# First layer of network one: exponentials without a row maximum, and transposed attention from a loaded adjT

**Profiler page.** How to read it: one execution, slowest core, us unless ns; L and a number is a source line. 1 busy time by engine, 2 the same in 40 slices (tenths; PEclk the granted TensorE clock), 3 DMA queues, 4 the chain that set the end, 5 groups by cost and what they waited for, 6 DMA issues and landing times.

```text
span 1748.0 us, 37398 instructions
## 1 busy us (share of the span) xinstructions
PE 1721.0 (98%) x11776; PEld 1709.8 (98%) x11776; DVE 1435.3 (82%) x3939; ACT 1023.0 (59%) x2158; POOL 734.9 (42%) x933
## 2 busy tenths in 40 slices
PE   7999999999999999999999999999999999999996
PEld 7999999999999999999999999999999999999996
DVE  6888888888888888888878888888888888888886
ACT  5565555556555655565655566656565655656564
POOL 4655566555656555668712221222212122211222
PEclk9999999999999999999999999999999999999998
DMA  5110111111111101121222101222011220212210
GB/s 203 44 59 30 60 48 60 42 32 58 51 57 53 49 30 60 51 97 43 72 64 64 61 29 45 66 63 66 24 50 61 66 63 24 66 45 66 63 42 19
DMA packets 82103, 98.16 MB, mean 56 GB/s; under 512 B 5152, under 2 KB 80416, under 8 KB 82080
## 3 DMA queue, kind: packets, MB, share of 16 engines
q1 hardware_dynamic: 82080, 97.87, 17.5%
HBM read 72.69 MB, written 25.17 MB: 56 GB/s over the span
## 4 chain that ended last, share of the span: by engine, by line
PE 96%; POOL 1%; ACT 1%; DVE 1%; issue 1%; DMA 1%; SPq 0%; ACTq 0%; DVEq 0%; POOLq 0%
PE n_ps_w L71 11%; PE n_ps_w L81 11%; PE n_ps_w L76 11%; PE n_ps_wh L71 8%; PE n_ps_wh L76 8%; PE n_ps_wh L1030 8%; PE n_ps_ctx L76 4%; PE n_ps_ctx L81 4%; PE n_ps_lin L76 4%; PE n_ps_lin L81 4%; PE n_ps_lin L71 4%; PE n_ps_ctx L71 4%; PE n_ps_u L1051 3%; PE n_ps_u L1052 3%; PE n_ps_u L357 3%; PE n_ps_u L1053 3%
## 5 line engine op out<-in xcount | busy, mean ns | idle before, releaser
L548 POOL TENSOR_TENSOR n_proj_lo<-n_proj,n_proj_hi 128x384 fp32r<-128x384 f32 x256 | 260.7, 1021 | 62.0 <-ACT n_proj_hi L471 61.8
L1215 POOL TENSOR_TENSOR n_c_sigma<-n_c_var,n_half 128x2 f32<-128x2 f32 x64 | 44.5, 695 | 566.3 <-DVE n_c_var L1317 566.3
L71 PE MATMUL n_ps_w<-n_w_hi,hT_halves 128*128 128x384 f32 x1152 | 271.6, 343 | 1.2 <-ACT n_ident_r L533 1.2
L81 PE MATMUL n_ps_w<-n_w_lo,hT_halves 128*128 128x384 f32 x1152 | 262.7, 335 | 0.0
L76 PE MATMUL n_ps_w<-n_w_hi,hT_halves 128*128 128x384 f32 x1152 | 262.6, 335 | 0.0
L471 ACT ACTIVATE n_proj_hi<-n_proj 128x384 fp32r<-128x384 f32 x256 | 133.0, 519 | 165.8 <-DVE n_proj L732 164.7
L732 DVE TENSOR_TENSOR n_proj<-n_ps_w,row 128x384 f32<-128x384 f32 x256 | 142.1, 555 | 83.4 <-PE n_ps_w L81 78.4
L76 PEld LDWEIGHTS n_ps_w<-n_w_hi,hT_halves 128*128 128x128 f32 x1152 | 206.1, 188 | 0.0
L81 PEld LDWEIGHTS n_ps_w<-n_w_lo,hT_halves 128*128 128x128 f32 x1152 | 206.0, 188 | 0.0
L71 PEld LDWEIGHTS n_ps_w<-n_w_hi,hT_halves 128*128 128x128 f32 x1152 | 194.9, 189 | 1.5 <-ACT n_ident_r L533 1.5
L1151 ACT ACTIVATE n_wh_hi<-n_ps_wh 128x512 fp32r<-128x512 f32 x192 | 113.4, 591 | 95.5 <-PE n_ps_wh L1030 95.2
(11 more groups left out here) (144 smaller groups left out, 4790.2 us busy)
## 6 DMA issues: line engine op xcount, KB each, us to landing
x_in<-x SPq DMA_DIRECT2D x64, 384.0 KB, 4.3
x_res<-x SPq DMA_DIRECT2D x64, 384.0 KB, 3.6
x<-x_out SPq DMA_DIRECT2D x32, 384.0 KB, 2.8
out<-x_out SPq DMA_DIRECT2D x32, 384.0 KB, 2.8
adj_in<-adj SPq DMA_DIRECT2D x64, 128.0 KB, 3.9
n_w_raw<-weights SPq DMA_DIRECT2D x9, 576.0 KB, 6.5
adjT<-adj_t SPq DMA_DIRECT2D x32, 128.0 KB, 2.5
row<-rows SPq DMA_DIRECT2D x12, 192.0 KB, 8.4
```

The costliest lines, as they stand in the source:

```text
L71: pe.matmul(out, a_hi, b_hi, start=(i == 0), stop=False)
L81: last = pe.matmul(out, a_hi, b_lo, start=False, stop=(i == len(pairs) - 1))
L548: pool.tensor_tensor(proj_lo[:, b, m], proj[:, b, m], proj_hi[:, b, m].bitcast(F32), ALU.subtract).then_inc(proj_lo_ready, 1)
```

**Timings so far.**

| | before |
|---|---|
| median of 3 runs | 1749.55 us (1749.09 to 1749.98) |
| the profiled execution: its time, its span | 1749.79 us, 1748.0 us |
| TensorE busy | 1721.0 us (98%) |
| VectorE busy | 1435.3 us (82%) |
| ScalarE busy | 1023.0 us (59%) |
| GpSimd busy | 734.9 us (42%) |
| TensorE's share of the chain that ended last | 96% |

**Task.**

```python
h = jnp.maximum(_layernorm(x, axis=-1), 0.0)
x = x + _L0_gnn_ref(h, adj, ...)          # network one, two layers
h = jnp.maximum(_layernorm(x, axis=-1), 0.0)
x = x + _L1_gnn_ref(h, adj, ...)          # network two, two layers

def layer(h, params):                      # a layer of network one
    u = jnp.einsum('bid,bjd->bij', h, h) / temper      # temper = sqrt(384)
    a = jax.nn.softmax(u, axis=-1)
    delta = a * adjacency_matrix
    attn = delta / (jnp.sum(delta, axis=-1, keepdims=True) + 1e-10)
    hl = h @ wl.T + b_l
    hs = h @ ws.T + b_s
    hr = h @ wr.T + b_r
    diag_a = jnp.diagonal(attn, axis1=1, axis2=2)
    ctx = (jnp.einsum('bij,bjd->bid', attn * upper, hl) + diag_a[..., None] * hs
           + jnp.einsum('bij,bjd->bid', attn * lower, hr))
    mean = ctx.mean(-1, keepdims=True)
    var = ctx.var(-1, keepdims=True)
    o = (ctx - mean) / jnp.sqrt(var + LN_EPS) * g + beta
    return (jax.nn.relu(o), None)
```

**Modification.** In first-layer steps VectorE adds the two parts of the scores without a maximum, and ScalarE takes the exponential with no bias. Since the scores are symmetric, the exponentials are too, and their product with a loaded transposed adjacency is the transposed attention; VectorE forms it in SBUF. TensorE's transposes of the attention are left out in these steps, the diagonal is taken from `delta` in SBUF, and mask and diagonal stand ahead of the bias of projection 3. SyncE loads adjT for each first-layer step. Second-layer steps and network two are as before, apart from counts of semaphores.

```diff
@@ -261,6 +264,10 @@
                 sp.dma_start(adj_in[s][:], adj_g[bass.ds(i * STREAMS + s, 1)].rearrange("a p b d -> (a p) b d")
                              ).then_inc(adj_loaded[s], 16)
+            def load_adjT(i, s):
+                sp.dma_start(adjT[s][:], adj_t_g[bass.ds(i * STREAMS + s, 1)].rearrange("a p b d -> (a p) b d")
+                             ).then_inc(adjT_loaded[s], 16)
             def store_x1(i, s):
                 sp.dma_start(x1_g[bass.ds(i * STREAMS + s, 1)].rearrange("a p b d -> (a p) b d"),
                              x_out[s][:]).then_inc(x1_stored[s], 16)
@@ -293,10 +302,15 @@
                 load_res(0, s)
             def turn(it, load_next):
-                a_adj_used, a_normed, a_summed, b_adj_used, b_normed, b_summed = (
+                a_adjT_used, b_adjT_used, a_adj_used, a_normed, a_summed, b_adj_used, b_normed, b_summed = (
                     sp.to_reg(v) for v in (
+                        after(it, 0, 1, 1), after(it, 1, 1, 1),
                         after(it, 2, G, G), after(it, 4, 1, 1), after_group(it, 0, G, G),
                         after(it, 3, G, G), after(it, 5, 1, 1), after_group(it, 1, G, G)))
+                sp.wait_ge(aT_ready, a_adjT_used)
+                load_adjT(it + 1, 0)
+                sp.wait_ge(aT_ready, b_adjT_used)
+                load_adjT(it + 1, 1)
                 sp.wait_ge(delta_done, a_adj_used)
                 load_adj(it + 1, 0)
                 sp.wait_ge(o_ready, a_normed)
@@ -378,17 +392,18 @@
                 high_pass(pe, ps_w[:, n % 3, 0:D], pairs)
                 low_passes(pe, ps_w[:, n % 3, 0:D], pairs).then_inc(proj_psum, 1)
-            def transpose_attn(it, k, first=False):
+            def transpose_attn(it, k):
                 pe.wait_ge(delta_done, after(it, k, G, G))
-                if not first:
-                    pe.wait_ge(ctx_done, after(it, k, G, 0))
+                pe.wait_ge(ctx_done, after(it, k, G, 0))
                 for b in range(G):
                     last = pe.transpose(ps_ctx[:, b, D:D + S], delta[:, b, :], ident)
                 last.then_inc(aT_psum, 1)
-            def context(it, k, b):
+            def context(it, k, b, first=False):
                 pairs = [(aT_hi[:, b, m, :], aT_lo[:, b, m, :], proj_hi[:, b, m, :], proj_lo[:, b, m, :])
                          for m in range(2)]
+                if k % STEPS < STREAMS and not first:
+                    pe.wait_ge(ctx_done, after(it, k, G, 0))
                 pe.wait_ge(aT_hi_ready, after(it, k, 1, 1))
                 pe.wait_ge(diag_done, after(it, k, G, b + 1))
                 pe.wait_ge(proj_hi_ready, after(it, k, 2 * G, 2 * b + 2))
@@ -406,12 +421,13 @@
                 mirror_cross(it, k)
                 for n in range(1, 4):
                     project(it, k, n, first)
-                transpose_attn(it, k, first)
+                if k % STEPS >= STREAMS:
+                    transpose_attn(it, k)
                 transpose_o(it, k + 1)
                 project(it, k, 4, first)
                 project(it, k, 5, first)
-                context(it, k, 0)
-                context(it, k, 1)
+                context(it, k, 0, first)
+                context(it, k, 1, first)
                 if not last:
                     scores(it, k + 1)
@@ -482,7 +498,15 @@
             def exponential(it, k):
-                act.wait_ge(exp_bias_ready, after(it, k, 1, 1))
+                if k % STEPS < STREAMS:
+                    act.wait_ge(u_ready, after_group(it, group_of(k), 1, 1))
+                    for b in range(G):
+                        act.activation(prob[:, b, :], u[:, b, :], ACT.Exp, scale=SCALE,
+                                       accum_out=z_sum[:, b:b + 1]).then_inc(exp_done, 1)
+                    return
+                act.wait_ge(exp_bias_ready, after_group(it, group_of(k), 1, 1))
                 for b in range(G):
                     act.activation(prob[:, b, :], u[:, b, :], ACT.Exp,
                                    bias=exp_bias[:, b:b + 1], scale=SCALE,
@@ -699,13 +723,17 @@
                     last = dve.tensor_tensor(lo, hT[:], hi, ALU.subtract)
                 last.then_inc(hT_lo_ready, 1)
-            def score_max(it, k):
-
+            def score_sum(it, k):
+                if k % STEPS < STREAMS:
+                    dve.wait_ge(mirror_psum, after(it, k, 1, 1))
+                    dve.tensor_tensor(u[:], ps_u[:, :, 0, :], u_cross[:].bitcast(F32), ALU.add).then_inc(u_ready, 1)
+                    return
                 carried_wait(mirror_psum, after(it, k, 1, 1))
                 for b in range(G):
                     dve.tensor_tensor_reduce(u[:, b, :], ps_u[:, b, 0, :], u_cross[:, b, :].bitcast(F32), 1.0, LOWEST,
                                              ALU.add, ALU.max, row_max[:, b:b + 1]).then_inc(max_done, 1)
-                dve.wait_ge(max_done, after(it, k, G, G))
+                dve.wait_ge(max_done, after_group(it, group_of(k), G, G))
                 dve.tensor_scalar(exp_bias[:], row_max[:], -SCALE, None, ALU.mult).then_inc(exp_bias_ready, 1)
             def attention(it, k):
@@ -720,9 +748,13 @@
             def attn_diagonal(it, k):
-                carried_wait(aT_psum, after(it, k, 1, 1))
-                for b in range(G):
-                    dve.tensor_tensor_reduce(delta_diag[:, b, :], ps_aT[:, b, :], ident, 1.0, 0.0,
+                if k % STEPS < STREAMS:
+                    carried_wait(delta_done, after(it, k, G, G))
+                else:
+                    carried_wait(aT_psum, after_group(it, group_of(k), 1, 1))
+                for b in range(G):
+                    source = delta if k % STEPS < STREAMS else ps_aT
+                    dve.tensor_tensor_reduce(delta_diag[:, b, :], source[:, b, :], ident, 1.0, 0.0,
                                              ALU.mult, ALU.add, diag[:, b:b + 1]).then_inc(diag_done, 1)
             def proj_bias(it, k, n):
@@ -734,8 +766,17 @@
             def mask_attn(it, k):
-                dve.wait_ge(aT_psum, after(it, k, 1, 1))
-                a = ps_aT[:].unsqueeze(2).to_broadcast([P, G, 2, S])
+                if k % STEPS < STREAMS:
+                    s = k % STREAMS
+                    dve.wait_ge(adjT_loaded[s], loads_until(it, group_of(k)))
+                    dve.wait_ge(exp_done, after(it, k, G, G))
+                    dve.tensor_tensor(u[:], prob[:], adjT[s][:], ALU.mult).then_inc(deltaT_done, 1)
+                    dve.wait_ge(deltaT_done, after_group(it, group_of(k), 1, 1))
+                    a = u[:].unsqueeze(2).to_broadcast([P, G, 2, S])
+                else:
+                    dve.wait_ge(aT_psum, after_group(it, group_of(k), 1, 1))
+                    a = ps_aT[:].unsqueeze(2).to_broadcast([P, G, 2, S])
                 mask = const[:, C_UPPER:C_UPPER + 2, :].unsqueeze(1).to_broadcast([P, G, 2, S])
                 dve.tensor_tensor(aT[:], a, mask, ALU.mult).then_inc(aT_ready, 1)
@@ -746,15 +787,20 @@
             def step(it, k):
                 proj_bias(it, k, 0)
-                score_max(it, k)
+                score_sum(it, k)
                 if k in (1, 2):
                     x_stats_of(it, k + 1, 0)
                 proj_bias(it, k, 1)
                 attention(it, k)
                 proj_bias(it, k, 2)
-                proj_bias(it, k, 3)
-                mask_attn(it, k)
-                attn_diagonal(it, k)
+                if k % STEPS < STREAMS:
+                    mask_attn(it, k)
+                    attn_diagonal(it, k)
+                    proj_bias(it, k, 3)
+                else:
+                    proj_bias(it, k, 3)
+                    mask_attn(it, k)
+                    attn_diagonal(it, k)
                 if k in (2, 3):
                     x_shift_of(it, k)
                 attn_low(it, k)
@@ -948,6 +994,8 @@
                              x_out[s][:]).then_inc(out_stored[s], 16)
             for s in range(STREAMS):
+                sp.wait_ge(first.aT_ready, after(iters - 1, s, 1, 1))
+                sp.wait_ge(first.adjT_loaded[s], 16 * iters)
                 load_adjT(0, s)
             for s in range(STREAMS):
                 sp.wait_ge(first.x_loaded[s], 16 * (iters + 1))
```

More of the change, by code:

```diff
@@ L99, in __init__ @@
         self.done = done
-Done = namedtuple("Done", "w_hi_ready w_lo_ready x_loaded adj_loaded hT_lo_ready max_done proj_out ctx_done proj_psum "
+Done = namedtuple("Done", "w_hi_ready w_lo_ready x_loaded adj_loaded adjT_loaded aT_ready hT_lo_ready max_done proj_out ctx_done proj_psum "
                           "o_ready res_o_ready scaled_ready x1_ready res_loaded c_shift_ready c_shift c_rstd")
@@ L137, in __init__, with network_one @@
         self.x1_stored = [ctx.enter_context(nc.semaphore(f"x1_stored{s}")) for s in range(STREAMS)]
-def network_one(nc, sems, shared, x, adj, weights, rows, columns, consts, x1):
+def network_one(nc, sems, shared, x, adj, adj_t, weights, rows, columns, consts, x1):
```

(13 more changed lines are left out.)

**Forecast.** TensorE, busy for 98% of the span, was taken to bound the kernel; each first-layer step loses 0.5 to 1.2 us to waits and gains 0.2, likeliest net 0.6, times 32 or 19 us, giving 1769 us, range 1746 to 1790.

**Outcome.** Run time went up by 3.0%.

| | before | after |
|---|---|---|
| median | 1749.45 us (1749.09 to 1749.98, 6 runs) | 1802.66 us (1802.11 to 1803.37, 6 runs) |
| ratio, 95% interval | | 1.0303 [1.0292, 1.0314] |
| span of the profiled execution | 1748.0 us | 1800.3 us |

The account below looks back on a forecast made before the run.

Parts of the forecast that it names:

- TensorE bounds the kernel, and only new waits or work taken from it move the time: Both networks: TensorE is busy for 98% of the span, so only work taken off it or new waits on it count.
- The row maximum is worth nothing by itself: First-layer steps: row maximum and its bias were VectorE work under a busy TensorE, so removing them alone gains nothing.
- Two transposes less give back 0.21 us a step, 6.7 us in all: Network one's 32 first-layer steps: dropping both attention transposes takes 0.21 us each step off TensorE, 6.7 us in all.
- An operation on two SBUF tiles waits for GpSimd, about 0.7 us a time: Product, mask and diagonals on SBUF tiles, while GpSimd forms low halves: one such wait adds about 0.7 us.
- ScalarE's order carries the delay to the attention's halves: ScalarE takes the fourth projection's high half before the attention's, so product and diagonals delay attention halves and next step's hT.
- Delay of 1.2 us unblocked, one wait of 0.7 us more, against 0.7 us of room: First-layer step: product 0.4, diagonals 0.4, high half 0.4 to 0.5, plus a GpSimd wait, against TensorE's low-half room; loses 0.5 to 1.2 us.
- The same sum times 32, net 0.6 us a step, 19 us: All 32 first-layer steps: waits less the 0.2 us gain, net 0.3 to 1.0, likeliest 0.6 us each, 19 us in all.

**Why the prediction was right in direction and wrong in size.**

The forecast was 1769 us, between 1746 and 1790; the kernel went from 1749.45 to 1802.66 us. The main cause of the 53 us: the diagonal (and the mask) moved to SBUF sources and so into GpSimd's way, and the fourth bias moved behind them, so that each such wait went on to ScalarE, to both halves of the attention and to TensorE, whose matmuls had had no gap. It is shown from both sides. With the product written to PSUM and read from there, and the bias back ahead of mask and diagonals, the changed kernel took 1751.24 us in place of 1802.66, with every other part of the change in it. Singly, the PSUM source brought 27.6 us back (1775.05 us), 0.81 us in each of the two first-layer steps of a turn, and the order 9.3 us (1793.41 us), together 51.4 us: more than their sum, since either alone leaves the other to make waits. Steps are measured here from one start of the second part of the scores to the next; two first-layer steps follow each other in a turn.

- *TensorE bounds the kernel, and only new waits or work taken from it move the time.* Right: its matmuls in 60 to 780 us went from 720.0 to 690.8 us, and its waits, which were none before, stand in the first-layer steps that got longer.
- *The row maximum is worth nothing by itself.* Right: taken away alone it gave 1748.62 us against 1749.95, ratio 0.9992 [0.9982, 1.0002].
- *Two transposes less give back 0.21 us a step, 6.7 us in all.* Right in the step, absent from the total. From the start of the last low-half matmuls ahead of them to the transposes of the hidden rows it was 0.74 us before (302.42 to 303.16) and 0.52 us after (305.92 to 306.44). With the product in PSUM and the bias back ahead, the first of the two first-layer steps took 13.10 us against 13.32; but the second took 13.69 us against 13.30, since hidden-row transposes and scores start late there, and the time was 1751.24 us, 1.3 us above the kernel before.
- *An operation on two SBUF tiles waits for GpSimd, about 0.7 us a time.* Right in kind and near in size: product and mask ran free (0.41 and 0.69 us), the second diagonal too (0.28 us), but the first diagonal took 1.10 us beside a GpSimd subtraction, not 0.28. It fell to 0.28 us with a PSUM source, and to 0.29 us with SBUF sources when the GpSimd subtraction beside it was cut to 2 columns (1778.36 us).
- *ScalarE's order carries the delay to the attention's halves.* Right: the mask was done at 307.54 us and its high half started at 309.72 us, 0.43 us behind the high half of the fourth projection. The order alone, put into the kernel before, gave 1762.67 us against 1750.27, 12.4 us.
- *Delay of 1.2 us unblocked, one wait of 0.7 us more, against 0.7 us of room.* Right for the first of the two first-layer steps of a turn: the attention's low half came 1.70 us later in the step, and the step grew by 0.8 us, from 13.32 to 14.09 us, inside the 0.3 to 1.0 us that were given.
- *The same sum times 32, net 0.6 us a step, 19 us.* This is the step that failed. The second first-layer step of a turn grew by 2.55 us, from 13.30 to 15.85 us, so that the two together cost 3.3 us a turn, where the prediction had 1.2. It was priced like the first, but it starts with VectorE behind from the first (its first bias starts 1.93 us into the step, 1.00 before; with the order alone changed it was 1.93 us too), and its products with adj took 1.00 and 1.08 us where they had taken 0.69 and 0.28 us. In the first step the products with adj had met GpSimd before the change already, so nothing was added there (1.00 and 1.09 us before, 0.99 and 1.09 after). The mask was therefore done 0.9 us later in the second step than before (7.20 against 6.27 us) and 0.25 us earlier in the first (6.01 against 6.26 us). Behind the mask both steps then lost about the same, 2.0 and 2.2 us, to the blocked diagonal, the bias and the high half ahead of the attention's. In all, the second step's high half started 3.1 us later than before (9.38 against 6.30 us). At its end TensorE waited 0.77 us for the high half; at the transposes, 0.48 us for normalised hidden rows, a wait that the prediction didn't name.

Lines of that second step in the timeline of the kernel after, with the products with adj and the late high half:

```profile
319.12 2.02 POOL L572 TENSOR_TENSOR n_proj_lo<-n_proj,n_proj_hi 128x384 fp32r<-128x384 f32 x2
319.27 1.00 DVE L746 CUSTOM_DVE_ANT_0 n_delta<-n_prob,adj_in 128x128 f32<-128x128 f32 x1
...
320.20 1.08 DVE L746 CUSTOM_DVE_ANT_0 n_delta<-n_prob,adj_in 128x128 f32<-128x128 f32 x1
...
325.00 0.61 ACT L541 ACTIVATE n_aT_hi<-n_aT 128x512 fp32r<-128x512 f32 x1
...
325.94 0.61 PE L71 MATMUL n_ps_ctx<-n_proj_hi,n_aT_hi 128*128 128x384 f32 x2 [0.77 <-ACT n_aT_hi L541]
```

and in that of the kernel before:

```profile
301.08 0.69 DVE L718 CUSTOM_DVE_ANT_0 n_delta<-n_prob,adj_in 128x128 f32<-128x128 f32 x1
...
301.70 0.28 DVE L718 CUSTOM_DVE_ANT_0 n_delta<-n_prob,adj_in 128x128 f32<-128x128 f32 x1
...
304.33 0.63 ACT L517 ACTIVATE n_aT_hi<-n_aT 128x512 fp32r<-128x512 f32 x1
```

With the maximum alone taken away the products with adj lengthened too (a mean of 701 ns in place of 552), and cost nothing (1748.62 us against 1749.95). That there was room behind them, which order and diagonals used up in the changed kernel, is the likely reading; no run isolates it.

**What to carry to other kernels.**

When work moves from TensorE to VectorE, look at where its operands lie and what GpSimd does in those microseconds, and not at VectorE's busy share (82% before, 83% after): one operand in PSUM kept an operation at 0.28 us that took 1.10 us on two SBUF tiles beside a GpSimd subtraction. Free PSUM room took a product of SBUF tiles for 10 ns more, and its readers stayed out of GpSimd's way. And follow a moved instruction through every engine's fixed order to the next step and the one after; a delay that one step nearly absorbs may be carried into the next and add to what is lost there.

**What the runs showed of the hardware.**

- The waits come per instruction. In the changed kernel with the fourth bias put back ahead of mask and diagonals, GpSimd was busy back to back, and the mask, both diagonals and the low half each waited anew (1.39, 1.10, 1.09 and 1.47 us in one step, against 0.69, 0.28, 0.28 and 0.68 us where nothing held them up).
- It goes both ways: in the changed kernel GpSimd's subtraction, 1.02 us by itself, took 1.29 us when it began during VectorE's mask on SBUF tiles.
- A VectorE product of two SBUF tiles, 128x256, took 407 ns into SBUF and 417 ns into PSUM.
